# A macaron transformer on eight cores: a new fixed order of the pieces of work on every engine

## What was changed

The order of the calls in each engine's `body` is a new one, and `emit` runs `body` for one more n at both ends, as the offsets now reach further. The pieces themselves, their buffers and their waits are as before. In the new order the copies of VectorE are laid at other times than the instructions of GpSimd. An offset that is shifted by 4 together with n is the same place in the cycle, one step later. In the diff, cut in the parts of ScalarE, VectorE and GpSimd, the hunks are, in order: `emit`, the DMA queue, TensorE, ScalarE, VectorE, GpSimd.

```diff
--- before.py
+++ after.py
@@ -330,7 +330,7 @@
                 if m in steps:
                     work(m)
 
-            for n in range(steps.start - 2, steps.stop + 3):
+            for n in range(steps.start - 3, steps.stop + 4):
                 body(n, GROUPS * n, unit, step)
 
 
@@ -398,14 +398,14 @@
 
             def body(n, u, unit, step):
 
-                unit(keep_past_keys, u + 1)
+                unit(keep_past_keys, u + 2)
+                unit(load_parts, u + 2)
+                step(next_rotary, n - 3)
+                unit(load_parts, u - 3)
+                unit(keep_past_keys, u + 5)
+                unit(keep_past_keys, u + 7)
                 unit(load_parts, u + 3)
-                unit(keep_past_keys, u)
-                unit(keep_past_keys, u + 3)
-                step(next_rotary, n)
-                unit(load_parts, u + 5)
-                unit(load_parts, u + 6)
-                unit(keep_past_keys, u + 6)
+                unit(keep_past_keys, u + 8)
 
@@ -681,48 +681,48 @@
 
             def body(n, u, unit, step):
 
+                step(centre, n - 2)
+                unit(spread_keys, u - 2)
                 unit(mask_scores, u - 2)
+                step(variance, n - 2)
+                unit(keys, u - 1)
+                unit(heads, u - 4)
                 step(spread_rstd, n - 2)
+                unit(lengths, u - 1)
                 unit(scores, u - 2)
                 step(gates, n - 2)
                 step(ups, n - 2)
+                unit(mask_scores, u - 1)
                 step(down, n - 2)
-                unit(mask_scores, u - 1)
+                unit(project_heads, u - 4)
                 unit(spread_keys, u - 1)
                 unit(keys, u)
                 unit(queries, u)
                 unit(some_values, u, 0)
+                unit(mask_scores, u)
+                unit(lengths, u)
                 unit(heads, u - 3)
-                unit(lengths, u)
-                unit(keys, u + 1)
                 unit(scores, u - 1)
                 unit(some_values, u, 1)
+                unit(keys, u + 1)
+                unit(queries, u + 1)
                 unit(spread_keys, u)
-                unit(queries, u + 1)
                 unit(some_values, u + 1, 0)
-                unit(mask_scores, u + 1)
+                unit(keys, u + 2)
+                unit(lengths, u + 1)
                 unit(heads, u - 2)
-                unit(lengths, u + 1)
-                unit(project_heads, u - 4)
-                unit(mask_scores, u)
+                unit(scores, u)
                 unit(project_heads, u - 3)
-                unit(scores, u)
                 unit(queries, u + 2)
                 unit(spread_keys, u + 1)
-                unit(keys, u + 2)
+                unit(project_heads, u - 2)
                 unit(heads, u - 1)
-                unit(project_heads, u - 2)
+                unit(some_values, u + 1, 1)
+                unit(mask_scores, u + 1)
                 unit(lengths, u + 2)
-                unit(some_values, u + 1, 1)
+                unit(scores, u + 1)
                 unit(project_heads, u - 1)
-                unit(scores, u + 1)
                 unit(queries, u + 3)
-                step(centre, n - 1)
-                unit(spread_keys, u + 2)
-                step(variance, n - 1)
-                unit(keys, u + 3)
-                unit(heads, u)
@@ -937,52 +937,52 @@
             def body(n, u, unit, step):
 
...
-                unit(some_values, u, 1)
-                unit(place_past, u - 2)
-                unit(square_keys, u + 1)
-                unit(exponentials, u - 1)
-                unit(square_queries, u + 1)
...
+                step(affine, n - 1)
                 unit(guess_lengths, u + 3)
-                step(affine, n - 1)
                 step(gates, n - 1)
                 unit(place_own, u + 1)
                 step(next_input, n + 1)
+                unit(exponentials, u + 2)
                 unit(place_past, u + 1)
-                unit(exponentials, u + 2)
                 unit(square_keys, u + 4)
                 unit(square_queries, u + 4)
+                unit(place_keys, u + 3)
                 unit(some_values, u + 4, 0)
-                unit(place_keys, u + 3)
+                unit(split_weights, u + 4)
+                unit(guess_lengths, u + 4)
                 unit(save_values, u + 1)
+                unit(place_own, u + 2)
+                unit(some_values, u + 4, 1)
+                unit(square_keys, u + 5)
+                unit(place_past, u + 2)
+                unit(square_queries, u + 5)
+                unit(exponentials, u + 3)
+                unit(place_keys, u + 4)
...
+                unit(place_own, u + 4)
+                unit(place_past, u + 4)
+                step(keep_centred, n)
+                step(square_centred, n)
+                unit(split_weights, u + 6)
+                step(guess_deviations, n)
+                unit(exponentials, u + 5)
+                unit(square_keys, u + 7)
+                unit(square_queries, u + 7)
+                unit(place_keys, u + 6)
+                unit(save_values, u + 4)
+                unit(split_weights, u + 7)
@@ -1257,60 +1257,60 @@
             def body(n, u, unit, step):
 
+                unit(key_products, u - 2)
+                unit(clamp_lengths, u - 2)
+                unit(transpose_probs, u - 4)
+                unit(query_products, u - 2)
+                unit(maxima, u - 3)
+                step(residual, n - 2)
+                unit(root_lengths, u - 2)
+                unit(subtract_max, u - 3)
+                unit(place_own, u - 4)
+                unit(queries_by_token, u - 2)
+                unit(normalise_keys, u - 2)
+                unit(place_keys, u - 2)
+                step(root_variances, n - 2)
+                unit(sum_rows, u - 3)
+                unit(query_products, u - 1)
+                step(scale_by_rstd, n - 2)
+                unit(clamp_lengths, u - 1)
+                unit(transpose_probs, u - 3)
+                unit(key_products, u - 1)
+                unit(maxima, u - 2)
+                unit(subtract_max, u - 2)
+                step(hide, n - 2)
+                unit(root_lengths, u - 1)
+                step(finish, n - 2)
+                unit(place_own, u - 3)
+                step(next_low_input, n)
+                unit(sum_rows, u - 2)
                 unit(normalise_keys, u - 1)
                 unit(queries_by_token, u - 1)
                 unit(place_keys, u - 1)
-                unit(sum_rows, u - 2)
                 unit(key_products, u)
+                unit(clamp_lengths, u)
                 unit(transpose_probs, u - 2)
-                unit(clamp_lengths, u)
                 unit(query_products, u)
                 unit(root_lengths, u)
                 unit(maxima, u - 1)
+                unit(queries_by_token, u)
+                unit(subtract_max, u - 1)
+                unit(key_products, u + 1)
+                unit(normalise_keys, u)
                 unit(place_own, u - 2)
-                unit(subtract_max, u - 1)
-                unit(normalise_keys, u)
                 unit(place_keys, u)
                 unit(sum_rows, u - 1)
-                unit(key_products, u + 1)
-                unit(queries_by_token, u)
                 unit(clamp_lengths, u + 1)
+                unit(query_products, u + 1)
                 unit(transpose_probs, u - 1)
-                unit(query_products, u + 1)
                 unit(root_lengths, u + 1)
                 unit(maxima, u)
+                unit(subtract_max, u)
                 unit(place_own, u - 1)
-                unit(subtract_max, u)
+                unit(queries_by_token, u + 1)
                 unit(normalise_keys, u + 1)
...
-                unit(key_products, u + 2)
-                unit(transpose_probs, u)
-                unit(clamp_lengths, u + 2)
-                unit(query_products, u + 2)
...
-                unit(key_products, u + 3)
-                unit(clamp_lengths, u + 3)
-                unit(sum_rows, u + 1)
-                step(scale_by_rstd, n - 1)
-                unit(query_products, u + 3)
-                unit(transpose_probs, u + 1)
-                unit(maxima, u + 2)
-                unit(subtract_max, u + 2)
...
@@ -1391,26 +1391,26 @@
             def body(n, u, unit, step):
 
-                unit(normalise_probs, u - 2)
-                unit(split_weights, u - 1)
-                unit(rotate_keys, u)
-                unit(rotate_queries, u)
-                unit(scale_scores, u - 1)
-                unit(normalise_probs, u - 1)
...
+                unit(rotate_keys, u - 13)
+                unit(scale_scores, u - 14)
+                unit(normalise_probs, u - 14)
+                unit(rotate_keys, u - 12)
+                unit(split_weights, u - 12)
+                unit(rotate_queries, u - 12)
+                unit(scale_scores, u - 13)
+                unit(normalise_probs, u - 13)
```

(81 more changed lines are left out.)

1 line of the change is left out of this document (removed).

## The computation

```python
def attn_layer(x, Wqkv, qs, ksc, Wo):          # 16 heads of 64, windows of 32 tokens
    q, k, v = jnp.split(x @ Wqkv, 3, -1)       # then split into heads
    q = l2norm(q) * qs
    k = l2norm(k) * ksc
    q = q * cos * scale + rotate_half(q) * sin * scale
    k = k * cos * inv + rotate_half(k) * sin * inv
    out = local_attention(q, k, v)             # softmax over own and previous window
    return out @ Wo

def ffn_layer(x, g, bln, W1, b1, W2, b2):
    xn = (x - mu) / jnp.sqrt(var + 1e-05) * g + bln
    a, gate = jnp.split(xn @ W1 + b1, 2, -1)
    return a * jax.nn.gelu(gate, approximate=False) @ W2 + b2

for i in range(DEPTH):                         # the stack, DEPTH = 6
    x = attn_layer(shift_tokens(x), ...) + x
    x = ffn_layer(shift_tokens(x), ...) + x

x = x + 0.5 * stack(_layernorm(x))
x = x + attention(_layernorm(x))
x = x + 0.5 * stack(_layernorm(x))
```

## The kernel as it stood

| what | before |
|---|---|
| median of 3 runs | 1056.54 us (1054.44 to 1081.81) |
| profiled execution: its time | 1056.42 us |
| profiled execution: span on the slowest core | 1054.6 us |
| TensorE matmuls, busy | 946.3 us (90%) |
| ScalarE, busy | 842.9 us (80%) |
| VectorE, busy | 826.0 us (78%) |
| GpSimd, busy | 487.6 us (46%) |
| chain that ended last, by engine | PE 63%, ACT 12%, DVE 12%, issue 11%, POOL 1% |

### Its profile

How to read it: one execution, slowest core, us unless ns; L and a number is a source line. 1 busy time by engine, 2 the same in 40 slices (tenths; PEclk the granted TensorE clock), 3 DMA queues, 4 the chain that set the end, 5 groups by cost and what they waited for, 6 DMA issues and landing times.

```text
span 1054.6 us, 30577 instructions; the slowest of 8 cores (1050.0 to 1054.6 us)
## 1 busy us (share of the span) xinstructions
PE 946.3 (90%) x11104; PEld 717.3 (68%) x11104; DVE 826.0 (78%) x2053; ACT 842.9 (80%) x1936; POOL 487.6 (46%) x463
## 2 busy tenths in 40 slices
PE   5799999999999999999857779999999999999995
PEld 3577777767777777677644557777777777777674
DVE  4988888888988888889624587887877978878782
ACT  3689889898988988989832378888888889888884
POOL 7455545545545545545400244444544544454330
PEclk9999999999999999999988789999989999999896
DMA  8400220230040040022200040040220220400100
GB/s 248 112 11 2 61 63 1 50 74 2 23 102 2 2 112 12 2 64 60 81 1 1 1 117 7 8 116 2 61 63 2 62 62 2 117 7 2 17 7 8
DMA packets 67411, 46.10 MB, mean 44 GB/s; under 512 B 52032, under 2 KB 55872, under 8 KB 67136
## 3 DMA queue, kind: packets, MB, share of 16 engines
q1 hardware_dynamic: 67264, 44.15, 16.3%
HBM read 37.67 MB, written 0.18 MB: 36 GB/s over the span
## 4 chain that ended last, share of the span: by engine, by line
PE 63%; ACT 12%; DVE 12%; issue 11%; POOL 1%; DVEq 0%; DMA 0%; ACTq 0%; POOLq 0%; SPq 0%
PE psum L567 12%; PE psum L607 6%; PE psum L428 6%; PE psum L438 5%; PE psum L594 5%; PE psum L489 4%; PE psum L651 4%; PE psum L492 3%; PE psum L490 3%; ACT squares L868 3%; PE psum L678 2%; ACT band L847 2%; PE psum L523 2%; DVE q_terms L1136 2%; PE psum L525 1%
## 5 line engine op out<-in xcount | busy, mean ns | idle before, releaser
L1375 POOL TENSOR_TENSOR probs<-probs,inv_sum 128x512 f32<-128x512 f32 (+1 forms) x96 | 89.8, 935 | 331.8 <-DVE inv_sum L1095 331.8
L567 PE MATMUL psum<-khat,q_rotated 128*32 128x256 f32 x2608 | 167.0, 386 | 11.5 <-issue 11.5
L1383 POOL TENSOR_TENSOR k_rotated<-k_terms 128x512 f32<-128x512 f32 (+2 forms) x96 | 107.0, 1115 | 75.2 <-DVE k_terms L1136 75.2
L489 PE MATMUL psum<-xs,wqk_split 128*128 128x256 f32 (+2 forms) x384 | 124.5, 324 | 18.3 <-ACT xs L794 9.1
L1390 POOL TENSOR_TENSOR q_rotated<-q_terms 128x512 f32<-128x512 f32 (+2 forms) x96 | 106.9, 1114 | 69.3 <-DVE q_terms L1136 69.0
L567 PEld LDWEIGHTS psum<-khat,q_rotated 128*32 128x32 f32 x2608 | 82.0, 110 | 69.5 <-issue 28.2
L1136 DVE SCALAR_TENSOR_TENSOR k_terms<-psum,vecs,rotary 128x512 f32<-128x512 f32 (+2 forms) x192 | 118.1, 657 | 2.4 <-ACT squares L868 2.2
L1368 POOL TENSOR_TENSOR probs<-probs,inv_q 128x512 f32<-128x512 f32 (+1 forms) x96 | 89.9, 936 | 64.3 <-DVE probs L1125 63.6
L1136 DVE SCALAR_TENSOR_TENSOR q_terms<-psum,vecs,rotary 128x512 f32<-128x512 f32 (+2 forms) x192 | 118.0, 655 | 0.2 <-issue 0.2
L492 PE MATMUL psum<-xs,wqk_split 128*128 128x256 f32 (+2 forms) x384 | 114.1, 297 | 4.0 <-DVE xs L1056 3.9
L832 ACT ACTIVATE band<-probs_t 32x256 f32<-32x256 f32 (+1 forms) x288 | 109.3, 380 | 9.9 <-DVE probs_t L1104 5.7
(11 more groups left out here) (136 smaller groups left out, 2055.5 us busy)
## 6 DMA issues: line engine op xcount, KB each, us to landing
wqk<-w_qk_dram SPq DMA_DIRECT2D x48, 256.0 KB, 5.3
wv<-w_v_dram SPq DMA_DIRECT2D x12, 512.0 KB, 7.1
wo<-w_o_dram SPq DMA_DIRECT2D x12, 512.0 KB, 4.1
khat<-khat SPq DMA_DIRECT2D x48, 128.0 KB, 3.3
w<-w_dram SPq DMA_DIRECT2D x12, 341.0 KB, 4.8
w<-w_dram SPq DMA_DIRECT2D x12, 192.0 KB, 5.4
rotary<-rot_dram SPq DMA_DIRECT2D x2, 1024.0 KB, 12.8
rotary<-rot_dram SPq DMA_DIRECT2D x1, 2048.0 KB, 7.7
```

The source lines that it names most:

```text
L489: mm(out, high, xs[:, 0, 0:TOK[n]], start=True, stop=False)
L567: last = mm(bank[WIN * q:WIN * (q + 1), j * width:(j + 1) * width], qr[:, ab, WIN * i:WIN * (i + 1)], khat[:, gw, ab, :, WIN * i:WIN * (i ...
```

## Forecast, written ahead of the run

It took the step time to be set by nearly full engines' fixed queues waiting for one another, TensorE most. Of 24 + 12 = 36 us it kept 16: 1056.5 - 16 = 1040 us, between 1012 and 1066.

## On the chip

Faster: a run takes 4.8% less time than it did.

Undisturbed executions took 1004.94 and 1005.01 us, against 1054.44 to 1056.54 us before: the ratio is 0.9521 (95% interval 0.948 to 0.9562), so the kernel is about 50 us faster.

A forecast was written before the change was run, and what follows sets the result against it.

The forecast's parts named there:

- keeping VectorE's copies apart from GpSimd: In the 96 units: worth little, even 0.1 us in each under 10 us, and most of it off the path.
- The head projection in the wait: TensorE after the down projection: a head projection placed in the wait for the next input saves up to 1 us a step, 24 us.
- That guess: TensorE between Z and the low input: the spread of the keys fills less than half of the 2.3 us.
- The step that failed: TensorE from Z's start to the low input's end: 2.3 us taken as waiting, less than half filled by the keys' spread.
- The exponentials behind the squares: ScalarE: a query's squares waited 0.51 us on the chain behind an exponential, which now comes after them: 12 us in all.
- The sum: Whole kernel: of 36 us from two side effects a little under half counts, 1056.5 - 16 = 1040 us.
- That ground: VectorE and ScalarE queues have little room and the step's next wait takes over, so under half of 36 us counts.
- the two moves that the forecast priced: Head projection into TensorE's wait, up to 24 us; exponential behind a query's squares on ScalarE, 12 us.
- The rival: Last key products, behind query products and a transpose, delay 24 steps by 1.38 us: 1090 us; chance of over 2% slower 0.13.

## Afterwards

### Why the kernel became faster, and by more than forecast

**The cause.** The steps became about 2.3 us shorter in the first run of the stack (42.3 and 41.9 us to 40.1 and 39.5, at full clock in both) and 2.6 us in the second (36.7 to 34.1 us on average). Five of the pieces of a step carry most of it. With just these put back in the changed kernel, in three groups that fit together over the engines, a step of the first run took 42.0 and 41.3 us, and over ten steps of each run 38.4 of the 48.9 us won were gone, about four fifths. The time was 0.9971 of the kernel before (0.996 to 0.9983), against 0.9521 for the full change, but 10 us of that came outside these steps.

The groups are the keys of a coming unit, begun ahead of the lengths, heads and scores of the unit before (projection, squares and products on three engines); the first head projection, moved into TensorE's wait behind the down projection; and the spread of the layer norm's deviation, moved ahead of a sum of lengths. TensorE's idle time shows two of them at work: it was 2.6 us of a step before, 1.1 after, and 1.8 with the five pieces put back. Without the head projection TensorE waits 0.55 us for the next input; without the keys of the coming unit it waits for the squares ahead of a sum of lengths, in the steps shown 0.40 us before and 0.61 us with the pieces put back. TensorE's share of the chain that ended last went from 63% to 35%, and to 60% with the pieces put back. A step's path from its low input to its end, which spans two steps of time, fell from 82.5 to 77.9 us, and went back to 81.5 us.

Some of this stays open. Of the groups only the head projection was also moved alone; how the rest divides was not measured. TensorE's idle time makes up 1.5 of the 2.4 us of the step looked at (41.9 to 39.5 us); the other 0.9 lies in its busy time, with nearly the same matmuls overlapping more, and why they do is not shown. The five pieces weren't moved by themselves into the old order, so it is not shown that they would win as much there, and part of the price of putting them back is a misfit of its own, as that longer wait shows.

**The copies are not the cause.** The forecast said that keeping VectorE's copies apart from GpSimd is worth little. These kernels can't say what the separation would be worth, as on the chip the copies weren't kept apart: 80 copies met GpSimd instructions for 19.4 us in all, before the change 74 for 14.8 us. The gain came without it, so the size given to it, under 10 us, was not put to the test. With the five pieces put back the copies met GpSimd for 19.3 us, and most of the gain was gone all the same. With only TensorE's order changed they met it for 4.9 us, and the kernel was 10.8% slower. A meeting does cost something: a pair of copies that began while GpSimd had 0.39 us to go took 1.09 us in place of 0.84. Over the traces before and after, a key copy (32x512) that began with 0.15 us or more of a GpSimd instruction left ended about 0.28 us behind that instruction, while one alone takes 0.42 us. The Trainium skill, in "SBUF — State Buffer", section "SBUF: two separate sides", says that the port pair which VectorE and GpSimd share is a lock: whichever instruction starts first (on VectorE, one in a two-port mode or with two inputs in SBUF) has it to its end, and the other waits. The copies agree with that, since they end at a fixed time behind the GpSimd instruction; of the 0.39 us of overlap they lost 0.25.

**The head projection in the wait: right in kind, too large in the first run.** The forecast counted up to 1 us a step, 24 us in all, from the 2.3 us between the finish of Z and the low input, less a guess that the spread of the keys fills under half. That guess held (1.04 us), but the first products of the keys stand there too, and the idle time of TensorE was 0.55 and 0.22 us, of which 0.21 stays. The step that failed is the reading of a piece of the chain as idle time: it is a delay, in which TensorE had other work. Moved alone in the old order, the piece made a step of the first run 0.35 us shorter and the kernel 6.5 us faster (ratio 0.9938, 0.9902 to 0.9973). On four of the cores, though, TensorE was granted only 0.81 of the clock for 139 us of that kernel's profiled execution. On the other four it won about 1 us a step in the second run (ten steps in 351.7 to 354.9 us for 363.8 to 367.1), where fewer stretches at the lower clock came too, and they took about 12 us less in all, in place of 24.

**The exponentials behind the squares: wrong.** The forecast took 0.51 us on the chain, 24 times, as 12 us. In ScalarE's timeline an exponential (L886, 0.63 us) runs there between two squares: it is work that stays in the queue wherever it stands. Moved alone, the exponentials left the steps of the first run at 42.4 and 42.2 us, no shorter than 42.3 and 41.9. In that kernel's trace the squares of the second unit ended 0.7 us sooner after the low input (11.3 for 12.0 us), but the first unit's exponentials 0.9 us later (21.0 for 20.1), and the sums of the rows with them (21.7 for 20.8).

**The sum: wrong in size.** From 36 us the forecast kept 16, on the ground that VectorE and ScalarE have little room and the step's next wait takes over; 50 came. That ground failed: ScalarE went from 90% to 97% of a step and VectorE from 87% to 93%, and many waits became shorter together, so the step could shrink to 39.5 us. The rest of the order was put at nothing, and most of the gain lies there: the two moves that the forecast priced won at most some 12 us and nothing where they were made alone. What it left out is, by the traces, the group of the keys, which fills TensorE's wait for the squares; the squares of the third unit ended at 18.9 us after the low input in place of 21.0. An earlier end of those squares isn't enough by itself: with the exponentials moved alone they ended at 20.3 us, and the step was no shorter. What the keys alone are worth is not shown.

**The rival didn't come.** The last key products, now behind the query products and a transpose, might have held up each step by 1.38 us, for 1090 us in all. The steps became shorter, and so did the path from the residual to Z, from 14.7 to 13.3 us.

**Why one engine's new order is no test of it.** With new orders on TensorE alone, on ScalarE alone, on both of them, or on VectorE and GpSimd, the kernel was 10 to 12% slower than before. One key product put back in the changed kernel made it 7.0% slower than the kernel before: TensorE stood for some 3.7 us in a step with keys whose bank VectorE had not given back. Such runs measure the misfit, and not the worth of the piece.

### What to carry to other kernels

Where several engines with fixed queues are nearly full, look for the work that begins late because ready work of another unit stands ahead of it, and move it together with its consumers on the other engines; a move on one engine alone can cost more than the whole gain. Before a wait on the chain is priced as idle time, read in the engine's own timeline how much of it is idle. What an order was made for is no guide to what it wins: count in the trace whether the intended effect took place at all.

### What the runs showed of the hardware

In one kernel a misfit cost more than its wait, and TensorE's clock fell with it. With one key product put back in the changed kernel, the clock fell to its lower level (1.2 of 2.4 GHz) for 3.4 or 6.8 us in nearly every step of the first run, after TensorE's wait of some 3.7 us, and a step took 45.2 us on average, 5.3 more than in the changed kernel. In the kernel before and in the changed one the clock stayed at the upper level between 100 and 500 us. The second run of the stack shows the same in small: the kernel before had eight stretches of the lower level between 650 and 960 us, the changed one four between 610 and 950 us. With the head projection alone moved into TensorE's wait, the ten steps of the second run had two to four such stretches on cores 4 to 7, where the kernel before had eight or nine. How much of the 26 us of that run comes through the clock was not separated.
